# Attention and gated feed-forward on one core: gate and up as two float32r passes, with a new order of the work

## The chip, the core and the metric

The kernel runs on one core of a Trainium2 chip. The time is that of one whole execution in device microseconds, as the median of three runs. The profile comes from one execution: it has one row for each instruction of the engines and queues. PE is the matrix engine (PEld its weight loads), DVE the vector engine, ACT the scalar engine, POOL the general engine; SP only starts DMA transfers here.

## The reference, cut to what matters

```python
def _layernorm(x, axis=-1, eps=1e-05):
    m = jnp.mean(x, axis=axis, keepdims=True)
    v = jnp.var(x, axis=axis, keepdims=True)
    return (x - m) / jnp.sqrt(v + eps)
...
# attention: B, S, D, H, HD = 4, 1024, 128, 16, 8
qkv = x @ Wqkv.T + bqkv
...
q = rms_norm(q, qn_w)
k = rms_norm(k, kn_w)
...
scores = jnp.einsum('bhsd,bhtd->bhst', q, k) * scale
attn = jax.nn.softmax(scores, axis=-1)
out = jnp.einsum('bhst,bhtd->bhsd', attn, v)
...
return out @ Wproj.T + bproj
...
# feed-forward: w_gate, w_up (384, 128), w_down (128, 384), whole numbers from -127 to 127
wg = _dequant(w_gate, x.dtype)   # w_int * (1 / 127)
...
h = jax.nn.silu(gate) * up
return jnp.einsum('bsh,dh->bsd', h, wd)
...
x = L0_attn_x
xn = _layernorm(x, axis=-1)
s = _L0_attn_ref(xn, ...)
g = _silu(_L0_ffn_ref(xn, ...))
x = x + s * g
```

All of it is float32. The four sequences of 1024 tokens give 64 pairs of a sequence and a head, with 1024 by 1024 scores each; that is where the exponentials come from.

## The kernel before, in words

**Units and steps.** The 4096 tokens are cut into eight units of 512 query tokens; units 2b and 2b+1 share sequence b and its keys and values. A unit is 32 steps: four quads of four heads, and for each quad eight tiles of 128 keys. In one step PE makes the scores of four heads for one tile of keys (`score_step`, L726: four float32r matmuls with 32 rows each, for heads have 8 numbers and each is split into a high and a low part, in all four products), ACT takes the exponential of these 128x2048 scores in two instructions (L854, 128x1024 each, "groups"), and PE multiplies the result of the step before with the values (`weigh_v`, L743: four heads in four column strips, in float32). The score banks are a ring of three groups in PSUM: the scores of step n+1 may be written once the first exponential of step n is done.

**The rest rides along.** All other matrix work is cut into pieces, and a plan for each unit says at which step PE runs which piece, always after `score_step` and before the next `weigh_v`: gate and up of the feed-forward (L619, one float32 matmul of 128x512 for each third of the 384 hidden units), down (L613, twelve of 128x128), the projection of the unit before (L625, four), and q, k, v of the unit two ahead (L591, twelve). Every piece writes the one PSUM bank `misc`, so a job's first piece waits until DVE has taken the job before it out (`free`), and DVE waits for a job's last piece (`filled`). A float32 matmul shows as two instructions in the trace, a float32r one as one.

**DVE** does, in the order in which the body of the unit is written: `take_heads` after every eighth step (L1100: it turns the heads' bank, which the next quad's first `weigh_v` must wait for, `o_free`), the taking of each job out of `misc`, the sums and the inverse roots of the q and k norm, the turning of q and k (`transposed_qk`, L980, 16 small transposes for each), their split into parts (`split_transposed`), and x: its statistics, its norm and its turning (`transposed_x`). The x statistics of all later units are made in unit 0 (L884, L894). POOL squares q and k and applies the norm.

**DMA.** q and k go through DRAM to get each head's rows into the strips that PE reads: DVE splits, SP stores (`store_q`, `store_k`), and loads quad by quad when the quad's banks are free (`load_quad`). Keys are stored by units and loaded for the whole sequence, 512 KB a quad, so the load of sequence b waits for the keys of both of its units.

**Start.** Before step 0 comes the prologue: x of two units is normalized and turned on PE, q, k and v of both are made, and the first quad's rows are built without DRAM. Around it PE runs matmuls of the identity (`keep_warm`, L670) whose result nobody reads. POOL multiplies the whole-number weights of the feed-forward by 1/127 (L497).

## Time and profile before

| | |
|---|---|
| median of 3 runs | 601.72 us (596.95 to 605.59) |
| the profiled execution | 597.27 us, its span 595.5 us |
| ACT busy | 508.6 us, 85% |
| PE busy | 537.5 us, 90% |
| DVE busy | 333.5 us, 56% |
| POOL busy | 58.5 us, 10% |
| mean granted clock of PE | 0.972 of full speed |
| first exponential starts, last one ends | 34.59 us, 584.57 us |

A timeline row has its start, its length, the engine, the line, the operation with output and inputs, a count if several equal instructions are merged, and in brackets how long the engine had been idle before and what ended that. PE's matmuls overlap in its pipeline, so the distance between two starts says more of a matmul's price than its length.

### The profile page before, as it was taken

How to read it: one execution, taken by the hardware profiler on the slowest of the kernel's cores; microseconds unless marked ns; L12 is line 12 of the kernel's file. 1: busy time of each engine (PE TensorE's matmuls, PEld its weight loads, DVE VectorE, ACT ScalarE, POOL GpSimd, SP SyncE). 2: the span in 40 equal slices, each digit the busy share in tenths (PEclk: the TensorE clock that was granted, in tenths of full speed). 3: DMA queues.
4: the chain of work that ended last, by engine and by line, in shares of the span. 5: the costliest groups of instructions: out<-in, count | busy, mean ns of one | idle time of the engine just before them, and what ended most of it. 6: DMA issues, size and time to landing. Idle time of an engine off the chain costs nothing.

```text
span 595.5 us, 10187 instructions
## 1 busy us (share of the span) xinstructions
PE 537.5 (90%) x3672; PEld 181.5 (30%) x3672; DVE 333.5 (56%) x921; ACT 508.6 (85%) x568; POOL 58.5 (10%) x182
## 2 busy tenths in 40 slices
PE   3978987999898999998998999998998989899983
PEld 2632332333232333333332333333332223122321
DVE  5785778668774587357762587355563531043012
ACT  0367896999696999998997989998998979999992
POOL 4330000010030001000030001000030000000000
PEclk9989998999897999999998999999999989999997
DMA  7027030001116020211007020211007020010000
GB/s 215 2 96 268 10 107 19 18 20 72 72 61 223 19 91 16 89 37 72 1 35 249 19 90 18 89 37 72 1 22 262 19 89 19 18 37 1 1 1 20
DMA packets 25413, 38.77 MB, mean 65 GB/s; under 512 B 2192, under 2 KB 11280, under 8 KB 25360
## 3 DMA queue, kind: packets, MB, share of 16 engines
q1 hardware_dynamic: 23776, 36.97, 17.7%
q10 hardware_dynamic: 1584, 1.12, 0.6%
q8 instruction: 30, 0.49, 0.3%
q14 instruction: 23, 0.19, 0.1%
HBM read 19.21 MB, written 18.87 MB: 64 GB/s over the span
## 4 chain that ended last, share of the span: by engine, by line
PE 54%; DVE 19%; ACT 8%; issue 8%; DMA 7%; DVEq 2%; ACTq 1%; SPq 1%
PE heads_o L743 25%; PE scores L726 11%; ACT probs L854 8%; PE misc L619 8%; DVE full L980 6%; PE misc L591 3%; PE misc L613 3%; DMA k_rows<-b_parts 3%; DMA q_ring<-q_rows 2%; PE misc L625 2%; DVE heads_t L1100 1%; DMA norm_w<-in_kn_w 1%; DVE b_parts L1017 1%; DVE full L1002 1%; DVE stats L884 1%
## 5 line engine op out<-in xcount | busy, mean ns | idle before, releaser
L854 ACT ACTIVATE probs<-scores 128x1024 f32<-128x1024 f32 x512 | 482.5, 1027 | 52.3 <-PE scores L726 48.9
L743 PE MATMUL heads_o<-probs,v_ring 128*32 128x512 f32 x2048 | 278.8, 617 | 16.8 <-DVE heads_t L1100 9.9
L726 PE MATMUL scores<-q_ring,k_ring 32*128 32x512 f32 x1024 | 132.0, 505 | 12.2 <-DMA q_ring<-q_rows 8.3
L726 PEld LDWEIGHTS scores<-q_ring,k_ring 32*128 32x128 f32 x1024 | 49.8, 184 | 232.2 <-ACT probs L854 189.9
L743 PEld LDWEIGHTS heads_o<-probs,v_ring 128*32 128x32 f32 x2048 | 41.2, 108 | 86.8 <-issue 51.6
L1100 DVE STREAM_TRANSPOSE heads_t<-heads_o 128x512 f32<-128x512 f32 x32 | 22.9, 717 | 69.0 <-PE heads_o L743 68.5
L619 PE MATMUL misc<-xT_ring,w_ffn 128*128 128x512 f32 x96 | 56.6, 673 | 2.4 <-DVE gate L1075 2.4
L613 PE MATMUL misc<-w_ffn,gate 128*128 128x128 f32 x192 | 47.1, 330 | 2.4 <-DVE gate L1075 2.4
L1078 DVE COPY y<-misc 128x512 f32<-128x512 f32 x8 | 5.5, 691 | 62.5 <-PE misc L613 62.5
L591 PE MATMUL misc<-wqkv,xT_ring 128*128 128x128 f32 (+1 forms) x146 | 36.1, 330 | 4.0 <-DVE v_all L1024 3.2
L980 DVE STREAM_TRANSPOSE full<-b_sq 32x128 f32<-32x128 f32 x112 | 33.9, 302 | 5.7 <-POOL b_sq L513 3.9
L613 PEld LDWEIGHTS misc<-w_ffn,gate 128*128 128x128 f32 x192 | 28.8, 190 | 25.9 <-issue 23.2
L980 DVE STREAM_TRANSPOSE full<-a_sq 32x128 f32<-32x128 f32 x96 | 29.0, 302 | 4.1 <-POOL a_sq L513 2.6
L980 DVE STREAM_TRANSPOSE xT_ring<-g_all 32x128 f32<-32x128 f32 x96 | 29.1, 303 | 1.7
L591 PEld LDWEIGHTS misc<-wqkv,xT_ring 128*128 128x128 f32 x146 | 21.8, 189 | 22.5 <-issue 17.7
L519 POOL COPY v_ring<-v_all 128x32 f32<-128x32 f32 x128 | 21.7, 225 | 58.5 <-PE heads_o L743 49.6
L1075 DVE SCALAR_TENSOR_TENSOR gate<-tanh_gate,misc 128x512 f32<-128x512 f32 x24 | 16.5, 688 | 16.5 <-PE misc L619 15.7
L1073 DVE COPY gate<-misc 128x512 f32<-128x512 f32 x24 | 16.4, 682 | 16.0 <-PE misc L619 16.0
L503 POOL TENSOR_TENSOR a_sq<-a_qk 128x256 f32<-128x256 f32 x12 | 7.4, 613 | 144.9 <-DVE v_all L1024 144.9
L619 PEld LDWEIGHTS misc<-xT_ring,w_ffn 128*128 128x128 f32 x96 | 15.1, 198 | 15.3 <-issue 9.6
L503 POOL TENSOR_TENSOR b_sq<-b_qk 128x256 f32<-128x256 f32 x12 | 7.4, 616 | 116.7 <-DVE v_all L1024 116.7
L1068 DVE SCALAR_TENSOR_TENSOR tanh_gate<-tanh_gate,gate 128x512 f32<-128x512 f32 x24 | 17.8, 741 | 1.1
(128 smaller groups left out, 286.5 us busy)
## 6 DMA issues: line engine op xcount, KB each, us to landing
q_ring<-q_rows SPq DMA_DIRECT2D x31, 256.0 KB, 2.9
k_ring<-k_rows SPq DMA_DIRECT2D x15, 512.0 KB, 4.7
k_rows<-a_parts SPq DMA_DIRECT2D x8, 512.0 KB, 3.3
q_rows<-a_parts SPq DMA_DIRECT2D x8, 512.0 KB, 3.5
k_rows<-b_parts SPq DMA_DIRECT2D x8, 512.0 KB, 3.6
q_rows<-b_parts SPq DMA_DIRECT2D x8, 512.0 KB, 3.8
x_all<-in_x SPq DMA_DIRECT2D x8, 256.0 KB, 7.7
out<-joined_x SPq DMA_DIRECT2D x8, 256.0 KB, 2.3
```

Of the source, the lines that this page charges most:

```text
L519: return nc.gpsimd.tensor_copy(v_ring[:, q, t, :, 0:HD], src.rearrange("p (h d) -> p h d", d=HD))
L591: return nc.tensor.matmul(bank[:, some], xT_ring[:, u % XT_SLOTS, t * P:(t + 1) * P], wqkv[:, some], start=start, stop=True)
L613: last = nc.tensor.matmul(misc[:, t * D:(t + 1) * D], gate[:, c, t * P:(t + 1) * P], w_ffn[:, 2, c * D:(c + 1) * D], start=c == 0, stop=c ...
L619: last = nc.tensor.matmul(misc_ap, w, xT_ring[:, i % XT_SLOTS, :], start=True, stop=True)
L726: last = nc.tensor.matmul(scores[:, (g + j // 2) % SRING, j % 2, :], k_ring[rows, q, t * P:(t + 1) * P].bitcast(F32R), q_ring[rows, q, :]. ...
L743: last = nc.tensor.matmul(heads_o[j * VW:(j + 1) * VW, :], v_ring[:, q, t, j, :], probs[:, (2 * n + j // 2) % PRING, j % 2, :], start=t == ...
L854: nc.scalar.activation(probs[:, g % PRING, :, :], scores[:, (i * GROUPS + g) % SRING, :, :], ACT.Exp, scale=SCORE_SCALE).then_inc(probs_re ...
L980: nc.vector.transpose(out.rearrange("p (t s) -> p t s", t=T)[b:b + VW, :, a:a + VW], tiles[a:a + VW, :, b:b + VW])
L1068: nc.vector.scalar_tensor_tensor(tanh_gate[:, arg, :], tanh_gate[:, arg, :], 1.0, gate[:, arg, :], ALU.add, ALU.mult)
L1073: nc.vector.tensor_copy(gate[:, arg, :], misc_ap).then_inc(free, 1)
L1075: nc.vector.scalar_tensor_tensor(gate[:, arg, :], tanh_gate[:, arg, :], 0.5, misc_ap, ALU.mult, ALU.mult).then_inc(free, 1)
L1100: return nc.vector.transpose(heads_t[:].rearrange("p b m -> p (b m)"), heads_o[:])
```

## The change

**Gate and up.** The weights stay the whole numbers that they are, in float32r; x is split into a high part (x rounded to float32r) and a low part (x minus the high part), by `parts_of_x`. Gate and up are then two float32r passes each, low and high, added up in PSUM; the factor 1/127 moves into the instruction with which DVE takes the result out. The two passes of a job may lie in different steps (`halves`) or in one (`whole`).

**Order.** Each unit has a new plan. A unit now begins with q, k, v of the unit two ahead; gate, projection and up come in its middle, down at its end. The turnings, norms and splits on DVE have steps of their own, chosen one by one; x's statistics are made a unit at a time. The split of q and k is two DVE instructions instead of three. Two turnings of unit 0 and 1 (`kT`, `qT`) are on PE.

**Keys by halves.** Each quad's keys are loaded as two transfers of 256 KB, one for each unit's keys, with a semaphore of their own for the second half, waited for at the quad's fifth tile. The store of the output comes later in SP's order.

**Prologue.** The bias rows come first on PE, for both units; of the repeated identity matmuls (8, 6 and 6 repeats before) one run of 4 repeats stays; ACT takes over squares and copies of the first unit and the conversion of the weights, which POOL did; POOL's large memset moves ahead.

The general path (for weights that would make the exponentials unsafe) is extended and not taken here; at the end, whether it is needed now also depends on the size of the weights, by a maximum on DVE and a 1x1 matmul in the last unit.

```diff
-PIECES = {"gate": 1, "up": 1, "kD": 1, "kT": 1, "proj": T, "qkv": 3, "down": HC * T}
+PIECES = {"gate": 2, "up": 2, "kD": 1, "kT": 1, "qT": 1, "proj": T, "qkv": 3, "down": HC * T, "check": 1}
...
+def halves(name, step):
+    return [(step + 2 * c + k, name, c, k) for c in range(HC) for k in range(2)]
...
+def whole(name, step):
+    return [(step + c, name, c, k) for c in range(HC) for k in range(2)]
...
-GATES = [(0, "gate", 0, 0), (1, "gate", 1, 0)] + PROJ + [(4, "gate", 2, 0)]
-MIXED = GATES + qkv_pieces(5) + whole("up", (17, 18, 19)) + spread("down", 0, (1,) * 12, 20)
-SECOND_PLAN = Plan(MIXED, (6, 12, 38), rms=(17, 18, 19, 20, 21), k_turn=23, q_turn=13, x_norm=26,
-                   x_turn=(27, 28, 29, 30))
-PREP_PLAN = Plan(MIXED, (6, 12, 38), rms=(17, 18, 19, 20, 21), k_turn=22, q_turn=6, x_norm=10,
-                 x_turn=(11, 12, 13, 14))
-LAST_PLAN = Plan(GATES + whole("up", (6, 8, 10)) + spread("down", 0, (1,) * 12, 11), (6, 12, 16), q_turn=6)
...
+QKV = [(0, "qkv", 0, 0), (1, "qkv", 0, 1), (1, "qkv", 0, 2)] + [
+    (2 + 3 * (t - 1) + k, "qkv", t, k) for t in range(1, T) for k in range(3)]
...
+def ffn_from(step):
+    return (halves("gate", step)[:4] + [(step + 4, "gate", 2, 0), (step + 4, "gate", 2, 1)]
+            + spread("proj", 0, (2, 2), step + 5) + halves("up", step + 7))
...
+FIRST_PLAN = Plan([(2, "kD", 1, 0), (3, "kT", 1, 0)] + whole("gate", 5) + [(10, "qT", 1, 0)] + whole("up", 12)
+                  + spread("down", 0, (2, 2, 1, 2, 2, 1, 2), 15)
+                  + [(22 + 2 * t + min(k, 1 if t < T - 1 else 2), "qkv", t, k) for t in range(T) for k in range(3)],
+                  None, (13, 15, 17), sums=((25, 0), (27, 1), (29, 2)), x_stats=11, x_rsqrt=(12, 13, 15, 15), x_norm=20,
+                  x_turn=(22, 23, 25, 26), x_parts=29)
+SECOND_PLAN = Plan(QKV + [(11, "kT", 2, 0)] + ffn_from(12) + spread("down", 0, (2, 2, 1, 2, 2, 1, 2), 25),
+                   3, (32, 35, 37), sums=((4, 0), (8, 1), (10, 2), (11, 3)), rms=(12, 14, 16, 18),
+                   k_turn=(21, 22, 24, 25), k_split=26, q_turn=(9, 10, 12, 13), q_split=17,
+                   x_stats=5, x_rsqrt=(6, 6, 6, 6), x_norm=27, x_turn=(28, 29, 30, 31), x_parts=30)
+PREP_PLAN = Plan(QKV + ffn_from(11) + spread("down", 0, (2, 1, 2, 1, 2, 1, 2, 1), 24),
+                 3, (30, 33, 35), sums=((4, 0), (8, 1), (10, 2), (11, 3)), rms=(12, 13, 14, 16),
+                 k_turn=(18, 20, 21, 24), k_split=25, q_turn=(2, 3, 3, 5), q_split=6,
+                 x_stats=9, x_rsqrt=(11, 11, 13, 13), x_norm=25, x_turn=(26, 27, 28, 29), x_parts=30)
+LAST_PLAN = Plan(halves("gate", 0) + spread("proj", 0, (1, 1, 1, 1), 6) + halves("up", 10)
+                 + spread("down", 0, (1,) * 12, 16), 3, (8, 12, 16), q_turn=(2, 3, 4, 5), q_split=7, x_parts=29)
+FINAL_PLAN = Plan(halves("gate", 0) + spread("proj", 0, (1, 1, 1, 1), 6) + halves("up", 10)
+                  + spread("down", 0, (1,) * 12, 16) + [(29, "check", 0, 0)], 3, (8, 12, 16))
+LAST_TANH_Y_GROUP, LAST_G2_STEP, W_MAX_STEP = 58, 30, 11
+Q1_STEPS = {4: (0, 1), 5: (2,), 6: (3,), 8: (4,)}
+X2_STATS_STEP, X2_NORM_STEP, X2_TURN, X0_PARTS_STEP = 9, 16, (17, 18, 18, 19), 2
...
+            def load_k(b, q, half):
+                some = slice(half * UNIT, (half + 1) * UNIT)
+                src = k_rows[b, QUAD * q:QUAD * (q + 1), :, :, :, some].rearrange("h d c r s -> (h d c r) s")
+                sp.dma_start(k_ring[:, q, some], src).then_inc((kq_loaded, k2_loaded)[half][q], 16)
...
-                if i > 0:
+                if i == UNITS - 1:
                     store_out(i - 1)
-                if i == UNITS - 1:
                     return
                 if i == 1:
                     store_k(2)
+                    sp.wait_ge(k_stored, 3 * K_STORED)
                 store_q(i + 1)
                 sp.wait_ge(q_stored, (i + 2) * Q_STORED)
+                load_quad(i + 1, 0)
+                if i > 0:
+                    store_out(i - 1)
+                load_quad(i + 1, 1)
+                load_quad(i + 1, 2)
+                if 0 < i < UNITS - 2:
+                    store_k(i + 2)
                 if i % 2:
-                    if i + 2 < UNITS:
-                        store_k(i + 2)
-                        sp.wait_ge(k_stored, (i + 3) * K_STORED)
-                    for q in range(QUADS):
-                        load_quad(i + 1, q)
-                else:
-                    for q in range(QUADS):
-                        if q == QUADS - 1 and 0 < i < UNITS - 2:
-                            store_k(i + 2)
-                        load_quad(i + 1, q)
+                    sp.wait_ge(k_stored, (i + 3) * K_STORED)
+                    for q in range(QUADS - 1):
+                        load_k((i + 1) // 2, q, 1)
+                load_quad(i + 1, QUADS - 1)
+                if i % 2:
+                    load_k((i + 1) // 2, QUADS - 1, 1)
...
+                    if (name, arg, piece) == ("gate", 0, 0):
+                        pe.wait_ge(x_split, i + 1)
                     w = w_ffn[:, 0 if name == "gate" else 1, arg * P:(arg + 1) * P]
-                    last = nc.tensor.matmul(misc_ap, w, xT_ring[:, i % XT_SLOTS, :], start=True, stop=True)
+                    part = x_lo[:] if piece == 0 else x_hi[:]
+                    last = nc.tensor.matmul(misc_ap, w.bitcast(F32R), part.bitcast(F32R), start=piece == 0, stop=piece == 1)
...
-            bias(0)
-            bias(1)
-            keep_warm(8, first_qkv[0])
...
-            keep_warm(6, first_qkv[2])
+            keep_warm(4, first_qkv[2])
...
+                elif t == T and i % 2 == 0:
+                    pe.wait_ge(k2_loaded[q], k2_landed(q, i))
...
+            act.wait_ge(ffn_loaded, FFN_DMAS * 16)
+            nc.scalar.activation(w_ffn[:].bitcast(F32R), w_int, ACT.Copy).then_inc(w_ready, 1)
...
+            def high_part(m, ws, src):
+                return nc.vector.tensor_scalar(ws.parts[:, m, 0, :].bitcast(F32R), src, norm_w[:, m:m + 1], None, ALU.mult)
+            def low_part(m, ws, src):
+                return nc.vector.scalar_tensor_tensor(ws.parts[:, m, 1, :], src, norm_w[:, m:m + 1], ws.parts[:, m, 0, :],
+                                                      ALU.mult, ALU.subtract)
...
+            def parts_of_x(u):
+                if u < 2:
+                    dve.wait_ge(xT_copied, u + 1)
+                x_t = xT_ring[:, u % XT_SLOTS, :]
+                nc.vector.tensor_copy(x_hi[:].bitcast(F32R), x_t)
+                dve.drain()
+                nc.vector.tensor_tensor(x_lo[:].bitcast(F32R), x_t, x_hi[:], ALU.subtract).then_inc(x_split, 1)
...
-                    nc.vector.tensor_copy(gate[:, arg, :], misc_ap).then_inc(free, 1)
+                    nc.vector.tensor_scalar(gate[:, arg, :], misc_ap, W_SCALE, None, ALU.mult).then_inc(free, 1)
```

Three places of the new order on which the prediction rests. First PE in a unit of the middle (unit 2), around gate. L726 and L823 are the scores, L743 and L840 the heads, L619 and L694 gate or up, L625 the projection. Before:

```order
L726 MATMUL scores<-q_ring,k_ring 128x512 x4
L619 MATMUL misc<-xT_ring,w_ffn 128x512
L743 MATMUL heads_o<-probs,v_ring 32x512 x4
L726 MATMUL scores<-q_ring,k_ring 128x512 x4
L619 MATMUL misc<-xT_ring,w_ffn 128x512
L743 MATMUL heads_o<-probs,v_ring 32x512 x4
L726 MATMUL scores<-q_ring,k_ring 128x512 x4
L625 MATMUL misc<-wproj,post_room 128x128 x2
```

Now:

```order
L823 MATMUL scores<-q_ring,k_ring 128x512 x4
L694 MATMUL misc<-x_lo,w_ffn 128x512
L840 MATMUL heads_o<-probs,v_ring 32x512 x4
L823 MATMUL scores<-q_ring,k_ring 128x512 x4
L694 MATMUL misc<-x_hi,w_ffn 128x512
L840 MATMUL heads_o<-probs,v_ring 32x512 x4
L823 MATMUL scores<-q_ring,k_ring 128x512 x4
L694 MATMUL misc<-x_lo,w_ffn 128x512
```

One float32 matmul in one step has become one float32r pass in each of two steps.

Second DVE in the same unit, around the turning of the first quad's heads (L1100, L1223), for which PE waits. `full<-b_sq` is the turning of q, `a_qk` and `v_all` take a job of q, k, v out. Before:

```order
L980 STREAM_TRANSPOSE full<-b_sq 32x4x32 x4
L1023 TENSOR_TENSOR a_qk<-misc,bqkv_b 128x256
L1024 TENSOR_TENSOR v_all<-misc,bqkv_b 128x128
L980 STREAM_TRANSPOSE full<-b_sq 32x4x32 x4
L1100 STREAM_TRANSPOSE heads_t<-heads_o 128x512
L1105 RECIPROCAL denom_r<-heads_t 128x16
L1107 TENSOR_TENSOR post_room<-heads_t,denom_r 128x16x8
```

Now:

```order
L1088 STREAM_TRANSPOSE full<-b_sq 32x4x32 x4
L1118 TENSOR_SCALAR b_parts<-full,norm_w 128x512
L1122 SCALAR_TENSOR_TENSOR b_parts<-full,norm_w,b_parts 128x512
L1138 TENSOR_TENSOR a_qk<-misc,bqkv_b 128x256
L1139 TENSOR_TENSOR v_all<-misc,bqkv_b 128x128
L1223 STREAM_TRANSPOSE heads_t<-heads_o 128x512
L1228 RECIPROCAL denom_r<-heads_t 128x16
```

The four transposes that stood right ahead of the heads are gone from there; only the taking of one job stands between.

Third SP's queue at the end of unit 1, where the keys of the next sequence are stored and loaded; in brackets the semaphores that an issue waits for. Before:

```order
L370 DMA k_rows<-b_parts 128x2x512 [waits k_stored,k_split,q_stored]
L370 DMA k_rows<-b_parts 128x2x512
L389 DMA k_ring<-k_rows 128x1024 [waits probs_used,k_stored]
L384 DMA q_ring<-q_rows 128x512
L389 DMA k_ring<-k_rows 128x1024 [waits probs_used]
```

Now:

```order
L441 DMA k_ring<-k_rows 128x512 [waits probs_used,q_stored]
L435 DMA q_ring<-q_rows 128x512
L452 DMA out<-joined_x 128x4x128 [waits out_ready]
L441 DMA k_ring<-k_rows 128x512 [waits probs_used]
L435 DMA q_ring<-q_rows 128x512
L441 DMA k_ring<-k_rows 128x512 [waits probs_used]
L435 DMA q_ring<-q_rows 128x512
L421 DMA k_rows<-b_parts 128x2x512 [waits k_stored,k_split]
L421 DMA k_rows<-b_parts 128x2x512
L441 DMA k_ring<-k_rows 128x512 [waits k_stored]
```

The first halves of three quads and their queries now stand ahead of the store of the sequence's second keys, and only the second halves behind it.

## Rows read from the trace of the kernel before

**Rows 1.** Busy times by unit (5 and 6: two units); columns: stretch, its length, PE, PEld, DVE, ACT, POOL, PEclk, DMA

```profile
34.59:112.20 77.61, 66.51 (x443) 21.34 (x444) 56.36 (x197) 62.20 (x68) 1.84 (x3) 0.93 0.26 96
112.20:181.80 69.60, 64.95 (x448) 21.13 (x448) 52.08 (x143) 62.38 (x69) 10.90 (x33) 0.98 0.16 60
181.80:318.00 136.20, 130.57 (x904) 43.09 (x904) 82.62 (x218) 124.88 (x136) 14.00 (x44) 0.97 0.19 68
318.00:452.50 134.50, 129.19 (x904) 42.80 (x904) 76.46 (x198) 124.86 (x137) 13.99 (x44) 0.99 0.19 67
452.50:521.00 68.50, 61.90 (x434) 18.46 (x434) 22.20 (x47) 61.81 (x69) 1.26 (x8) 0.98 0.19 69
521.00:584.60 63.60, 59.09 (x425) 17.41 (x424) 15.73 (x28) 62.46 (x70) 0.00 (x0) 1.00 0.03 10
```

**Rows 2.** Waits of ACT and PE; columns: waiter, releaser, sum us, times, longest

```profile
ACT probs L854 <- PE scores L726: 48.9, 47, 4.7
...
PE heads_o L743 <- DVE heads_t L1100: 9.9, 9, 3.6
```

**Rows 3.** Timeline of ACT in unit 7

```profile
525.37 1.94 ACT L854 ACTIVATE probs<-scores 128x1024 f32<-128x1024 f32 x2
...
527.19 0.63 ACT L794 ACTIVATE tanh_gate<-gate 128x512 f32<-128x512 f32 x1
...
571.63 12.94 ACT L854 ACTIVATE probs<-scores 128x1024 f32<-128x1024 f32 x14
```

**Rows 4.** Timeline of PE in steps of units 0 and 1

```profile
49.41 1.12 PE L619 MATMUL misc<-xT_ring,w_ffn 128*128 128x512 f32 x2
...
50.47 1.06 PE L743 MATMUL heads_o<-probs,v_ring 128*32 128x512 f32 x8
...
118.91 0.71 PE L625 MATMUL misc<-wproj,post_room 128*128 128x128 f32 x4
...
119.55 1.06 PE L743 MATMUL heads_o<-probs,v_ring 128*32 128x512 f32 x8
...
162.51 0.51 PE L726 MATMUL scores<-q_ring,k_ring 32*128 32x512 f32 x4
...
162.95 0.49 PE L613 MATMUL misc<-w_ffn,gate 128*128 128x128 f32 x2
...
163.37 1.06 PE L743 MATMUL heads_o<-probs,v_ring 128*32 128x512 f32 x8
...
164.36 0.51 PE L726 MATMUL scores<-q_ring,k_ring 32*128 32x512 f32 x4
```

**Rows 5.** Timeline of PE where unit 4 begins

```profile
319.20 0.51 PE L726 MATMUL scores<-q_ring,k_ring 32*128 32x512 f32 x4 [1.77 <-DMA q_ring<-q_rows]
```

**Rows 6.** Timeline of the prologue, DVE and PE

```profile
7.98 1.40 DVE L894 TENSOR_SCALAR rs_x<-mv 128x8 f32<-128x8 f32 x1
...
12.25 2.14 DVE L902 TENSOR_SCALAR g_all<-x_all,mv,ln_r 128x128 f32<-128x128 f32 x8
...
14.14 3.78 PE L670 MATMUL scores<-ident 128*128 128x128 f32 x16
...
15.76 2.43 DVE L1152 SCALAR_TENSOR_TENSOR shrink<-bound 128x1 f32<-128x1 f32 x1 [0.47 <-issue]
...
19.56 4.11 PE L591 MATMUL scores<-wqkv,xT_ring 128*128 128x384 f32 x12
...
23.94 0.42 DVE L914 TENSOR_REDUCE rs_t<-a_sq 128x32 f32<-128x256 f32 x1 [0.16 <-ACT a_sq L804]
...
34.03 0.50 PE L726 MATMUL scores<-q_ring,k_ring 32*128 32x512 f32 x4
```

**Rows 7.** Busy times of the first steps, columns as in rows 1

```profile
36.60:39.00 2.40, 2.33 (x12) 0.52 (x12) 1.79 (x9) 1.76 (x2) 0.00 (x0) 0.50 0.99 376
```

**Rows 8.** Timeline of PE, the first heads

```profile
36.67 1.94 PE L743 MATMUL heads_o<-probs,v_ring 128*32 128x512 f32 x8 [0.50 <-ACT probs L854]
```

**Rows 9.** Group of DVE instructions by line: busy us, mean ns, idle us before

```profile
L1017 DVE TENSOR_TENSOR a_parts<-full,a_parts 128x512 f32<-128x512 f32 x8 | 5.5, 692 | 0.6
```

More of the change, by code:

```diff
@@ L61 @@
 W_SCALE = 1.0 / 127.0
+W_LIMIT = 4095.5
 SCORE_SCALE = HD ** -0.5
@@ L1200, in _ @@
                 x_sums(range(u * T, (u + 1) * T))
-            x_rsqrt(range(2 * T))
+            for piece in range(4):
+                x_rsqrt(range(2 * T), piece)
             norm_x(0)
@@ new lines, in body @@
+                    if i == 1:
+                        for piece in RMS2_STEPS.get(n, ()):
+                            if piece == 0:
+                                sums_step(T - 1, 2)
+                                dve.drain()
+                            else:
+                                rms_step(piece, 2)
+                    for step, t in plan.sums:
+                        if step == n:
+                            sums_step(t, i + 2)
+                            if t == T - 1:
+                                dve.drain()
@@ new lines, in body @@
+                    if n == plan.k_split:
+                        split_transposed(1, i + 2)
+                    if i + 3 < UNITS:
+                        if n == plan.x_stats:
+                            x_sums(range((i + 3) * T, (i + 4) * T))
+                        for piece, step in enumerate(plan.x_rsqrt):
+                            if step == n:
+                                x_rsqrt(range((2 if i == 0 else i + 3) * T, (i + 4) * T), piece)
+                        if n == plan.x_norm:
+                            norm_x(i + 3)
+                            dve.drain()
+                        for a, step in enumerate(plan.x_turn):
+                            if step == n:
+                                transposed_x(i + 3, a)
```

409 lines of the change are left out of this document (246 added, 163 removed).

## The prediction

> **What bounds the kernel now.** I start with the windows by unit [rows 1]. ACT is busy for about 62 us in every unit, whether that takes 63.6 or 77.6 us; PE's time moves with the unit. Next is ACT's price without a wait. In unit 7 it runs back to back [rows 3]: 14 exponentials take 12.94 us and two take 1.94, so one costs 11.0/12 = 0.917 us and a step of two 1.835. A tanh is 0.63. With 512 exponentials and 32 tanh the floor between the first and the last exponential is 469.4 + 20.2 = 489.6 us, 61.2 a unit. The units add up to 550.0, which is 60.4 above it. The waits say what fills that: 48.9 us are ACT waiting for scores, 47 times, up to 4.7 us [rows 2]. So PE, or whoever holds it, sets the time wherever a unit exceeds 61.2.
>
> PE's steps come from starts in its timeline [rows 4]. From scores to the piece is 0.44 us (162.51 to 162.95), one 128x128 piece 0.42 (to 163.37), from the heads to the next scores 0.99 (to 164.36). A step without a piece is thus 1.42 to 1.43, with one small piece 1.85: just ACT's pace. Two small pieces are 0.64 (118.91 to 119.55), a step of 2.06, 0.23 above ACT. A whole float32 gate or up is 1.06 (49.41 to 50.47), a step of 2.48, 0.65 above. When ACT ends an exponential, PE writes the next scores, 0.51 long, while ACT has another 0.917 to do; less some 0.13 for the hand-overs, which I estimate, PE may be 0.28 late once without a wait. Each tanh on ACT gives it 0.63 more.
>
> Three more stalls show. A unit that begins a sequence waits 1.77 us for its queries from DRAM [rows 5], three times (units 2, 4, 6). PE waits for DVE to turn the heads nine times, 9.9 us in all, at most 3.6 [rows 2]. And the first scores start at 34.03 [rows 6].
>
> **Gate and up.** Six float32 matmuls a unit at 1.06 become twelve float32r passes. No row has a float32r matmul with 128 rows and 512 columns, so its price is bounded. Below: 0.22, what a second pair of small pieces adds in a step (0.64 − 0.42). Above: 0.53, half a float32 one, if the second pass saves nothing over half; and 1.06 if float32r gains nothing at 128 rows. I take 0.42, since the nearest row, the four float32r score matmuls of the same 512 columns [rows 4], passes in 0.44 for all four. A step with one pass is then 1.84, ACT's pace; one with both passes goes like a pair of small pieces, 2.06. Six excesses of 0.65 a unit go, 3.9 us, 31 over eight units, less what a tanh gave back before.
>
> **New order.** The order shows gate as single passes in consecutive steps, projection in pairs, and DVE with only a job's taking ahead of the heads. Per unit, excess over the 61.2 floor:
> Unit 0 has three tanh only, a floor of 60.6. Its six double passes and five double downs give 11 × 0.23 = 2.5; the turns on PE 0.3; cold first steps 2.2 (below); 0.5 each for the first rows and for DVE's extra load. 66.6 instead of 77.6.
> Unit 1: five doubles of down and one of qkv, 6 × 0.23 = 1.4, less the 0.28 lag, plus heads and turns 0.5: 62.8 instead of 69.6.
> Units 2 to 5: the run of downs at the end, 4 × 0.23 + 4 × 0.015 − 0.28 = 0.7; one qkv double 0.23; heads 0.3 (DVE's 9.9 us over 32 turns is 0.3 a turn, of which I keep a quarter, four times). The projection's pairs and the double pass of the last gate are paid by the tanh beside them. 62.4 each, 249.6 instead of 270.7.
> Unit 6 has no qkv and only single pieces: 61.5 instead of 68.5. Unit 7 has a floor of 61.8 with one tanh more: 62.1 instead of 63.6.
> Sum 502.6 against 550.0, a gain of 47.4 us. The 10.9 us after the last exponential I leave: the check of the weights is a 1x1 matmul at step 29, beside ACT's work.
>
> **DVE** is what this rests on. It gets the splitting of x (two 128x512 operations, 0.69 each by the nearest row [rows 9], 1.4 a unit) and each unit's own x statistics, which unit 0 did for all. It loses one of three operations in each split of q and k, also 0.69 [rows 9]. In a unit of the middle it goes from 41 us busy (82.62/2 of 68.1 [rows 1], a share of 0.61) to some 46 in 62.4 (0.74: 1.4 for x, about 4 for statistics and roots, less 0.7): more load in a shorter time, so I charge nothing only because at each turn of the heads and each job's end the new order leaves it done in time, by my walk with the rows' durations (closest: the first up, 0.13 us to spare). Its scale by 1/127 sits inside the taking that was there.
>
> **Keys by halves.** First halves and queries are in SP's order ahead of the store of the second keys, so the 1.77 us wait and the cold clock behind it (about 1.2) go in units 2, 4 and 6: this is inside the sums above. The added wait is on PE at a quad's fifth tile; behind it stand all scores and so ACT. The second half is needed some 8 us into the unit and should land before the unit begins. If it is late, units 2, 4 and 6 pay; by the wait it replaces, 3 × 1.77, about 5 us, which I leave in the range. The later store of the output holds queries behind it that are needed 16 us on: nothing.
>
> **Prologue.** In [rows 6] PE's identity matmuls from 14.14 and the bias rows put the first q, k, v at 19.56, though x is normalized by 14.39 (12.25 + 2.14). Now they follow the turning directly. Two short DVE operations are long there (L894 1.40, L1152 2.43, for 8 numbers and one): both beside POOL work that moves away; I take 1.2 and 2.3 off. q, k, v then start at about 14, the last sum (23.94, done 24.36) at about 18.2. From there to the scores nothing changes but one DVE operation less for each of q and k, 1.0 in all, and PE runs colder, 1 to 2 back. The weights' conversion on ACT costs nothing: ACT has no exponential before 34.59, and what waits for it is the first gate. The first exponential goes from 34.59 to about 28.5, a gain of 6 (bounds 4: the POOL neighbours stay, and 7.5: no cold cost).
>
> **A rule against the change.** In the first steps the granted clock was 0.50 [rows 7], 1.2 of 2.4 GHz, and the heads there took 1.94 us [rows 8] instead of 1.06 [rows 4], although identity matmuls ran before. With fewer of them I double the loss, from 1.1 to 2.2 us, which is in unit 0; where PE had steps of only small pieces, in unit 7, the clock stayed at 1.00 [rows 1], so I see no reason for a loss later. The Trainium skill, "TensorE: Matmul & The Clock Gate", Part 1, says that the engine is throttled by default and that activity releases it, which would make less PE work cost clock; the trace agrees for the start, and unit 7 does not show it for the loop. By it the steps after the second would be cold too, at 1.94 − 1.06 = 0.9 us each for the heads: a few us that stay within the range below.
>
> **Sum.** 595.5 − 47.4 − 6.0 = 542.1 span, 543.9 with the 1.77 us outside it. The profiled execution (597.27) lies 0.75% under the median, so 548 us. By the bounds: a pass at 0.22 gives nothing more, since ACT sets the pace, apart from the doubles, some 3 us; prologue and rounding 3 us; small waits of 1 us a unit give 8 more. The forecast's own range is 535 to 558.
>
> **Rivals.**
> 1. DVE or the queues late in part. For: nine head turns were late before, and DVE's share rises. Against: what stood ahead of the heads is moved away. If half of the 31 turns are late by 1.1 us (the mean of the nine), 17 us more: 565, between 558 and 575.
> 2. The pass at half of float32, 0.53, or 0.63 with its weight load open: each of the ten single steps of a unit is 0.11 to 0.21 above ACT's pace, some 1.3 to 1.9 us a unit with the doubles: 10 to 15 us, about 560.
> 3. The change does not do what it says: float32r on 128 rows costs as much as float32, 1.06. Then there are twelve excesses of 0.65 a unit, a third of it paid by the tanh and the lag: 5 us a unit, 40 in all: 588.
> 4. Slower: each turn of the heads waits for DVE. PE holds all scores behind it, so a late turn goes into the time whole. To use up the 54 us it must be late by more than 1.75 us on all 31 turns; at the longest seen, 3.6 [rows 2], 31 of them add 112: 660. For: DVE is a queue in order, and an operation of it that waits for a late `filled` holds the heads behind it. Against: in [rows 2] only nine of 32 were late, with the turning of q just ahead.
> 5. Better than 535: PE's doubles are hidden wholly and the prologue gains 8.
>
> **How the numbers follow.** Forecast 0.62, rival 1 0.15, rival 2 0.10, rival 3 0.05, rival 4 0.03, rival 5 0.05. The predicted time is the forecast's, 548. The range takes the forecast, rivals 1 and 2, and leaves rivals 3 to 5 out: 534 to 572. Two per cent, 12 us, is about what a measurement of this kernel can tell from none; faster is below 590. All but rival 4 and half of rival 3 lie there: faster 0.94, within 0.03, slower 0.03.
>
> **What would show it.** Right: ACT's waits for scores under 10 us in all; units 1 to 6 within 64 us; single passes 0.4 us apart from the heads; the first exponential before 30 us; no wait of PE for `q_ring` at a unit's start. Wrong: a wait of PE for heads turned by DVE at many quads (rivals 1, 4), passes of 0.6 (rival 2) or 1.06 (rival 3), a wait for the second half of the keys at the fifth tile, or a granted clock of 0.50 beyond the first steps.

## The result and the profile after

The changed kernel takes 545.74 us, the median of ten runs (544.17 to 546.63), against 598.18 for the kernel before (ten runs, 593.43 to 605.59): a ratio of 0.912, with a 95% interval of 0.909 to 0.915. The forecast was 548. The profiled execution took 544.44 us; its span is 542.6, against 595.5 before, so 52.9 came off the span.

First the windows by unit, columns as in [rows 1]. These stretches are cut within 0.1 us of the start of every 64th exponential.

```profile
27.53:93.45 65.92, 59.90 (x448) 20.71 (x448) 46.29 (x140) 61.85 (x68) 3.58 (x12) 1.00 0.33 113
93.45:157.12 63.67, 61.71 (x457) 21.22 (x454) 48.50 (x139) 61.83 (x70) 11.66 (x32) 1.00 0.27 96
157.12:220.59 63.47, 61.66 (x455) 21.32 (x455) 46.66 (x133) 61.94 (x69) 6.21 (x14) 1.00 0.18 63
220.59:283.00 62.41, 61.57 (x457) 21.25 (x453) 45.49 (x129) 61.57 (x68) 10.12 (x30) 1.00 0.24 81
283.00:345.36 62.36, 61.56 (x457) 21.22 (x453) 45.45 (x129) 61.56 (x68) 6.22 (x14) 1.00 0.18 64
345.36:407.79 62.43, 61.62 (x457) 21.25 (x453) 36.40 (x89) 61.57 (x68) 10.11 (x30) 1.00 0.23 81
407.79:469.13 61.34, 59.04 (x434) 18.55 (x430) 22.90 (x48) 61.22 (x69) 1.27 (x8) 1.00 0.15 48
469.13:531.00 61.87, 58.38 (x426) 18.18 (x426) 17.48 (x32) 61.85 (x70) 0.00 (x0) 1.00 0.03 10
```

ACT's busy time, fourth after the length, is now the unit's length but for 4.1 us in unit 0, 1.5 to 1.8 in units 1 and 2, and at most 0.9 later. Before, it was about 62 of 63.6 to 77.6 [rows 1]. (The stretches there were cut a little off the units. By every 64th exponential the kernel before has 77.6, 72.4, 68.0, 67.3, 67.2, 67.3, 66.8 and 63.5, with the same sum, and the changed kernel 66.0, 63.5, 63.6, three of 62.4, 61.2 and 61.9. The unit times below are cut in this way.) The loop went from 550.0 to 503.5 us, the prologue from 34.59 to 27.53, and the rest behind the last exponential from 10.9 to 11.6.

The waits of ACT for scores, which were 48.9 us in 47 waits [rows 2]; PE's waits ahead of the heads that the view puts under "issue"; and PE's waits ahead of a gate or up for DVE to take an up out:

```profile
ACT probs L967 <- PE scores L823: 5.8, 11, 1.5
...
PE heads_o L840 <- issue: 1.2, 2, 0.9
...
PE misc L694 <- DVE gate L1198: 1.3, 4, 0.4
```

PE's wait for the turning of the heads, 9.9 us in nine waits in [rows 2], does not stand under that name any more, but it is not wholly gone. The two waits under "issue" are of that kind: PE starts 0.1 us after DVE has turned the heads, in unit 0 and, after a wait of 0.30, in unit 2 (160.61, shown further down).

```profile
79.61 0.72 DVE L1223 STREAM_TRANSPOSE heads_t<-heads_o 128x512 f32<-128x512 f32 x1
...
80.43 1.06 PE L840 MATMUL heads_o<-probs,v_ring 128*32 128x512 f32 x8 [0.93 <-issue]
```

In PE's timeline of unit 3 a single pass and a double one stand side by side, to be read against [rows 4]:

```profile
248.80 0.50 PE L694 MATMUL misc<-x_hi,w_ffn 128*128 128x512 f32 x1
249.23 1.06 PE L840 MATMUL heads_o<-probs,v_ring 128*32 128x512 f32 x8
...
251.01 0.50 PE L694 MATMUL misc<-x_lo,w_ffn 128*128 128x512 f32 x1
251.35 0.40 PE L694 MATMUL misc<-x_hi,w_ffn 128*128 128x512 f32 x1
251.67 1.06 PE L840 MATMUL heads_o<-probs,v_ring 128*32 128x512 f32 x8
```

A pass costs 0.43 (248.80 to 249.23), two in a step 0.66 (251.01 to 251.67). At the start of unit 4, where [rows 5] had 1.77 us of idle time, the scores follow the heads without any:

```profile
281.52 1.06 PE L840 MATMUL heads_o<-probs,v_ring 128*32 128x512 f32 x8
282.52 0.50 PE L823 MATMUL scores<-q_ring,k_ring 32*128 32x512 f32 x4
...
283.37 1.06 PE L840 MATMUL heads_o<-probs,v_ring 128*32 128x512 f32 x8
284.36 0.51 PE L823 MATMUL scores<-q_ring,k_ring 32*128 32x512 f32 x4
```

The prologue, row by row against [rows 6]:

```profile
7.29 0.17 DVE L1008 TENSOR_SCALAR ln_x<-mv 128x8 f32<-128x8 f32 x1
...
13.60 4.99 PE L652 MATMUL scores<-wqkv,xT_ring 128*128 128x384 f32 x12
...
13.72 0.22 DVE L1274 SCALAR_TENSOR_TENSOR shrink<-bound 128x1 f32<-128x1 f32 x1 [0.52 <-issue]
...
17.96 0.41 DVE L1028 TENSOR_REDUCE rs_t<-a_sq 128x32 f32<-128x256 f32 x1
...
26.93 0.51 PE L823 MATMUL scores<-q_ring,k_ring 32*128 32x512 f32 x4 [0.17 <-DVE q_ring L1155]
```

The two drawn-out DVE operations went from 1.40 and 2.43 us to 0.17 and 0.22 (the first writes another tile now). The matmuls of q, k, v start at 13.60 instead of 19.56 and take 4.99 instead of 4.11, and the last sum ends at 18.4 instead of 24.4.

### The profile page after: what moved, and what is told of

Its sections match the earlier page's. It is cut to its first block, busy times and chain, and to the rows that moved or that the text cites. A ratio compares the mean times of both kernels' runs of the same rounds, so it can differ in the third digit from the quotient of the medians.

```text
span 542.6 us, 10244 instructions
## 1 busy us (share of the span) xinstructions
PE 512.0 (94%) x3658; PEld 179.8 (33%) x3658; DVE 331.4 (61%) x921; ACT 505.3 (93%) x573; POOL 60.8 (11%) x181
## 4 chain that ended last, share of the span: by engine, by line
PE 39%; ACT 29%; issue 21%; DVE 8%; DVEq 1%; ACTq 0%; DMA 0%
ACT probs L967 28%; PE heads_o L840 18%; PE scores L823 8%; PE misc L685 4%; PE misc L694 3%; PE misc L652 1%; PE scores L767 1%; PE misc L700 1%; DVE post_room L1244 1%; DVE full L1088 1%; ACT tanh_y L902 1%; PE scores L652 1%; DVE tanh_gate L1191 1%; DVE gate L1198 1%; DVE joined_x L1249 1%
## 5 line engine op out<-in xcount | busy, mean ns | idle before, releaser
L840 PE MATMUL heads_o<-probs,v_ring 128*32 128x512 f32 x2048 | 272.7, 604 | 8.7 <-ACT probs L967 6.0
L823 PE MATMUL scores<-q_ring,k_ring 32*128 32x512 f32 x1024 | 129.6, 495 | 5.7 <-ACT probs L967 4.8
L823 PEld LDWEIGHTS scores<-q_ring,k_ring 32*128 32x128 f32 x1024 | 49.1, 181 | 220.0 <-ACT probs L967 178.1
L840 PEld LDWEIGHTS heads_o<-probs,v_ring 128*32 128x32 f32 x2048 | 41.1, 107 | 56.8 <-ACT probs L967 29.8
L1223 DVE STREAM_TRANSPOSE heads_t<-heads_o 128x512 f32<-128x512 f32 x32 | 23.0, 717 | 55.1 <-PE heads_o L840 54.9
L685 PE MATMUL misc<-w_ffn,gate 128*128 128x128 f32 x192 | 40.0, 312 | 0.7 <-DVE gate L1198 0.7
L578 POOL COPY v_ring<-v_all 128x32 f32<-128x32 f32 x128 | 24.9, 248 | 70.3 <-PE heads_o L840 60.8
L1088 DVE STREAM_TRANSPOSE full<-b_sq 32x128 f32<-32x128 f32 x96 | 29.0, 303 | 1.9 <-POOL b_sq L572 0.2
L1196 DVE TENSOR_SCALAR gate<-misc 128x512 f32<-128x512 f32 x24 | 16.6, 692 | 19.0 <-PE misc L694 18.6
L694 PE MATMUL misc<-x_lo,w_ffn 128*128 128x512 f32 x48 | 24.0, 499 | 1.8 <-DVE gate L1198 1.3
L1201 DVE TENSOR_SCALAR y<-misc 128x512 f32<-128x512 f32 x8 | 5.5, 692 | 32.4 <-PE misc L685 32.4
L1088 DVE STREAM_TRANSPOSE full<-a_sq 32x128 f32<-32x128 f32 x80 | 24.2, 302 | 1.4
L694 PE MATMUL misc<-x_hi,w_ffn 128*128 128x512 f32 x48 | 22.8, 474 | 0.0
```

Of the source, the lines that this page charges most:

```text
L578: return nc.gpsimd.tensor_copy(v_ring[:, q, t, :, 0:HD], src.rearrange("p (h d) -> p h d", d=HD))
L685: last = nc.tensor.matmul(misc[:, t * D:(t + 1) * D], gate[:, c, t * P:(t + 1) * P], w_ffn[:, 2, c * D:(c + 1) * D], start=c == 0, stop=c ...
L694: last = nc.tensor.matmul(misc_ap, w.bitcast(F32R), part.bitcast(F32R), start=piece == 0, stop=piece == 1)
L823: last = nc.tensor.matmul(scores[:, (g + j // 2) % SRING, j % 2, :], k_ring[rows, q, t * P:(t + 1) * P].bitcast(F32R), q_ring[rows, q, :]. ...
L840: last = nc.tensor.matmul(heads_o[j * VW:(j + 1) * VW, :], v_ring[:, q, t, j, :], probs[:, (2 * n + j // 2) % PRING, j % 2, :], start=t == ...
L1088: nc.vector.transpose(out.rearrange("p (t s) -> p t s", t=T)[b:b + VW, :, a:a + VW], tiles[a:a + VW, :, b:b + VW])
```

## The experiments

Each kernel ran beside the kernel before. Where one is set against the changed kernel, the medians are compared: 545.74, and 545.71 when it ran again in the last group. Loop times come from one profile each, from the first exponential to the last; the changed kernel's is 503.5. The part behind the last exponential lies between 10.5 and 13.0 us over the profiles, so a difference of 1 or 2 us in one profile's span says little.

The kernels ran in three groups: first `fp32_gates`, `before_f32r`, `k_whole` and `warm_back`, then `whole_gates`, `heads_late`, `stats_unit0` and `tuned`, then the rest with the changed kernel. In the first two groups the changed kernel itself did not run. The kernel before had 600.05, 598.19 and 597.08 us there. For differences of 2 or 3 us this matters: by their ratios to the kernel before, `k_whole` (0.913) and `warm_back` (0.912) cannot be told from the changed kernel (0.912), and what is said of them rests on the medians across groups and on the profiles.

**Gate and up in float32 again, in the new order.**

```diff
-part = x_lo[:] if piece == 0 else x_hi[:]
-last = matmul(misc_ap, w.bitcast(F32R), part.bitcast(F32R), start=piece == 0, stop=piece == 1)
+if piece == 1:
+    last = matmul(misc_ap, w, xT_ring[:, i % XT_SLOTS, :], start=True, stop=True)
```

> The changed kernel with one part undone: gate and up are one float32 pass each again, in the step of their second half; the step of their first half has no piece. Order, keys by halves and prologue stay, and so does the splitting of x on DVE. Theory 1, the prediction's: a step with a whole float32 piece is 2.48 us against ACT's 1.835, and the empty step before it can give back only the 0.28 that the score groups allow. That is 0.37 a job, 2.2 us a unit, a part of it paid by the tanh: 12 to 18 us in all, 558 to 564. Rival: the new order made the gain, and float32 in an empty neighbourhood costs nothing: under 551.

560.12 us, ratio 0.934 (0.931 to 0.937): 14.4 above the changed kernel, as theory 1 had it. Units 3 to 5 take 64.2 instead of 62.4, so a job leaves 0.30 us where 0.37 was expected. PE's timeline:

```profile
191.13 1.12 PE L694 MATMUL misc<-xT_ring,w_ffn 128*128 128x512 f32 x2
192.19 1.06 PE L840 MATMUL heads_o<-probs,v_ring 128*32 128x512 f32 x8
193.18 0.51 PE L823 MATMUL scores<-q_ring,k_ring 32*128 32x512 f32 x4
```

The piece is 1.06 again. The empty step ahead of it cannot pay for it, since PE may not run ahead of ACT by more than the score groups let it.

**The two passes alone, in the kernel before.** DVE's two operations on x go to step 30 of the unit before (step 2 for the first unit), the factor 1/127 into the takings.

```diff
-last = matmul(misc_ap, w, xT_ring[:, i % XT_SLOTS, :], start=True, stop=True)
+for n, part in enumerate((x_lo[:], x_hi[:])):
+    last = matmul(misc_ap, w.bitcast(F32R), part.bitcast(F32R), start=n == 0, stop=n == 1)
...
+if i == 0 and n == 2: parts_of_x(0)
+if i + 1 < UNITS and n == 30: parts_of_x(i + 1)
```

> The kernel before with one part of the change alone: gate and up as two float32r passes in the step that each had, weights as whole numbers, and DVE's splitting of x at step 30 of each unit (step 2 for the first). Its order, its keys loaded whole and its prologue stay. Theory 1: a step falls from 2.48 to 2.06 us, 0.42 six times a unit: 2.5 us a unit, 20 in all, less up to 7 for what DVE's 1.1 us a unit delay: 578 to 585. Rival: DVE is the limit in that order and the extra work on it turns into waits for the heads: above 590.

587.52 us, ratio 0.980 (0.977 to 0.983): 12.5 less than the kernel before in its group (600.05), short of the 15 to 22 of theory 1 and more than the rival's. The profile is of the fastest of the five runs, 579.64; the others took 587.5 to 588.8. In it unit 0 stays at 77.5 us: PE waits there 3.58 us for heads that DVE turns, as before, and 3.44 for the next queries from DRAM, where the kernel before waited 2.27. So the passes are worth 12 to 14 us in either order, about a quarter of the gain.

**Both passes in one step, from unit 1 on.**

```diff
-return [(step + 2 * c + k, name, c, k) for c in range(HC) for k in range(2)]
+return [(step + 2 * c + 1, name, c, k) for c in range(HC) for k in range(2)]
```

> The changed kernel with both float32r passes of a gate or up job in the step of the second half, and none in the step of the first (units 1 to 7; unit 0 had it so). Theory 1, the lag rule: such a step is 2.06, 0.23 above ACT's pace, and the empty one ahead of it gives back up to 0.28; nothing is left, and the time stays within 2 us of the changed kernel's (544 to 548). With float32 in the same places 0.65 was above, and 0.37 was left. Rival: spreading the passes over two steps was worth the whole 0.23 each time, five or six times a unit: 1.2 to 1.4 us a unit, 8 to 10 in all, 554 to 556.

545.45 us, ratio 0.911 (0.905 to 0.918): no difference, theory 1. Units 3 to 5 are at 62.3 to 62.4. A step that is 0.23 too long costs nothing behind an empty one, one that is 0.65 too long costs 0.30. So 0.23 to 0.35 us of lateness are paid from elsewhere; the prediction's lag was 0.28, and the tanh may have paid a part.

**Three turnings of q right ahead of the heads.**

```diff
-q_turn=(2, 3, 3, 5), q_split=6,   # PREP_PLAN
+q_turn=(6, 7, 7, 7), q_split=8,
```

> The changed kernel with the turning of q in units 2 to 5 at steps 6, 7, 7, 7 (before: 2, 3, 3, 5) and its split at step 8: DVE has three turnings, 3.8 us, right ahead of the first quad's heads, four times in the program. Theory 1: the heads' bank comes free about 3.4 us after PE wants it, less the 0.28 lag: PE and with it ACT wait some 3 us in each of these four units, 12 us in all, 555 to 560; the waits stand under heads_o and heads_t. Rival: PE has pieces and scores enough, and ACT two groups, to work on meanwhile: under 550.

567.11 us, ratio 0.947 (0.940 to 0.954): 21.4 above the changed kernel, almost twice what theory 1 gave. The waits are as expected: 14.1 us in four, up to 3.5. But the four units grow by 5.0 to 5.8 each. PE's timeline, and the windows of that place with their columns as in [rows 1]:

```profile
180.76 1.21 PE L840 MATMUL heads_o<-probs,v_ring 128*32 128x512 f32 x8 [3.51 <-DVE heads_t L1223]
181.89 0.80 PE L823 MATMUL scores<-q_ring,k_ring 32*128 32x512 f32 x4
...
183.35 1.84 PE L840 MATMUL heads_o<-probs,v_ring 128*32 128x512 f32 x8
```

```profile
180.00:182.00 2.00, 1.24 (x12) 0.29 (x12) 1.76 (x5) 0.00 (x0) 0.00 (x0) 0.89 0.00 0
182.00:184.00 2.00, 2.00 (x10) 0.89 (x14) 1.82 (x6) 1.26 (x2) 0.00 (x0) 0.50 0.00 0
184.00:186.00 2.00, 2.00 (x18) 0.52 (x10) 0.44 (x5) 1.00 (x2) 0.00 (x0) 0.76 0.85 317
```

About 1 us into the work behind 3.5 us without a matmul the granted clock falls to 0.50, the lower of its two levels, and the heads of the next step take 1.84 instead of 1.06. The clock falls so behind all four waits. The rest of the price goes with it: 22.5 us over the four units for 14.1 of waits, 1.6 to one. This is read from the rows; no run holds the clock while the waits stay. The kernel before shows the same at its longest wait:

```profile
98.02 1.94 PE L743 MATMUL heads_o<-probs,v_ring 128*32 128x512 f32 x8 [3.58 <-DVE heads_t L1100]
```

**The statistics of x for units 4 to 7 back in unit 0.**

```diff
+if i == 0 and n in (22, 23): x_sums(range((4 if n == 22 else 6) * T, (6 if n == 22 else 8) * T))
+if i == 0 and n == 24:
+    for first in (4, 6):
+        for piece in range(4): x_rsqrt(range(first * T, (first + 2) * T), piece)
...
-if n == plan.x_stats:
+if i == 0 and n == plan.x_stats:
...
-if step == n:   # x_rsqrt
+if i == 0 and step == n:
```

> The changed kernel with the statistics of x for units 4 to 7 back in unit 0, at its steps 22 to 24, as the kernel before had them, and not in units 1 to 4. Theory 1: some 10 us of DVE's work in three steps of 1.85 hold up the turning of the heads at step 24 and the taking of q, k, v: unit 0 grows by 4 to 8 us, the later units gain nothing, since DVE holds nothing up there: 549 to 554. Rival: DVE has room for it even in unit 0: under 548.

553.54 us, ratio 0.925 (0.919 to 0.932): 7.8 more, theory 1. Unit 0 takes 74.4 instead of 66.0, of the 77.6 that it had before; no other unit is shorter by more than 0.1. DVE's timeline shows the statistics and the turning of x standing ahead of the heads:

```profile
79.74 1.64 DVE L997 BATCH_NORM_STATS2 stats<-x_all 128x6 f32<-128x128 f32 x8
...
81.45 0.64 DVE L1000 BATCH_NORM_AGGREGATE mv<-stats 128x2 f32<-128x6 f32 x8
...
82.17 1.25 DVE L1088 STREAM_TRANSPOSE xT_ring<-g_all 32x128 f32<-32x128 f32 x4
83.43 0.72 DVE L1223 STREAM_TRANSPOSE heads_t<-heads_o 128x512 f32<-128x512 f32 x1
```

**Keys behind the store of the second keys.**

```diff
 if i % 2 == 0:
     load_k(i // 2, q, 0)
+    load_k(i // 2, q, 1)
...
 store_q(i + 1)
+if i % 2:
+    store_out(i - 1)
+    if i < UNITS - 2: store_k(i + 2)
+    sp.wait_ge(k_stored, (i + 3) * K_STORED)
+    for q in range(QUADS): load_quad(i + 1, q)
...
-    for q in range(QUADS - 1): load_k((i + 1) // 2, q, 1)
```

> The changed kernel with one part undone: the keys of a quad are loaded behind the store of the sequence's second keys, both halves then (still two transfers). Theory 1: the wait at the start of units 2, 4 and 6 is back, 1.77 us each, and with it the cold steps behind it, 1.2 each: 9 us, 555; PE waits for q_ring or k_ring there, and nowhere else. Rival: with the new order the second keys are stored early enough that nothing waits: under 548.

Each quad's queries are loaded with its first half, so they stand behind that store too. 548.32 us, ratio 0.913 (0.910 to 0.916): by the medians 2.6 more, at the rival's edge; in the loop 3.8 (507.3). PE's waits at the start of units 2 and 4:

```profile
159.84 0.51 PE L827 MATMUL scores<-q_ring,k_ring 32*128 32x512 f32 x4 [1.88 <-DMA q_ring<-q_rows]
...
287.21 0.51 PE L827 MATMUL scores<-q_ring,k_ring 32*128 32x512 f32 x4 [0.98 <-DMA q_ring<-q_rows]
```

Unit 2 waits 1.88 us, unit 4 0.98 and unit 6 not at all; in the kernel before these waits were 2.45, 1.77 [rows 5] and 1.78. So the rest of the change had already taken off a part. Both halves still went as transfers of their own here; what one transfer of 512 KB would add was not tried.

**The identity matmuls back.**

```diff
+keep_warm(8, heads_o[:])           # ahead of the turning of x
...
-keep_warm(4, first_qkv[2])
+keep_warm(6, first_qkv[2])
...
+keep_warm(6, first_qkv[2])         # ahead of the first scores
```

> The changed kernel with the identity matmuls as before: 8 repeats ahead of the turning of x, 6 instead of 4 ahead of the first rows, and 6 ahead of the first scores. Theory 1: the 8 repeats stand in the way of the turning, 3.8 us at the cold clock of the start, of which about 1 is spent waiting for x anyway: the first exponential at about 30 instead of 27.5, the time 548 to 549; the clock of the first steps is no better for it. Rival, by which the matmuls warm the engine: the first steps and the prologue's matmuls are quicker, and the time is the same or less, 543 to 546.

548.19 us, ratio 0.912 (0.909 to 0.915): by the medians 2.5 more than the changed kernel, theory 1. The 16 matmuls (8 repeats, each two rows of the trace) run from 11.61 to 15.4, the turning of x starts at 15.18 instead of 11.71, and the first exponential comes at 30.75 instead of 27.53. What the rival says is there as well, only smaller: behind them the first half of the turning takes 0.68 instead of 1.12 us and q, k, v 4.11 instead of 4.99, and unit 0 takes 65.2 instead of 66.0 (the clock of its first steps is 1.00 in both profiles).

**The conversion of the weights back on POOL.**

```diff
+pool.wait_ge(ffn_loaded, FFN_DMAS * 16)
+nc.gpsimd.tensor_scalar(w_ffn[:].bitcast(F32R), w_int, 1.0, None, ALU.mult).then_inc(w_ready, 1)
...
-act.wait_ge(ffn_loaded, FFN_DMAS * 16)
-nc.scalar.activation(w_ffn[:].bitcast(F32R), w_int, ACT.Copy).then_inc(w_ready, 1)
```

> The changed kernel with the conversion of the weights back on POOL (3.1 us there) instead of ACT. If a POOL operation of that size holds up DVE's short operations beside it, as at 15.76 in the kernel before, a DVE operation of 0.15 to 0.4 us that starts beside it is drawn out to where POOL's ends, the sums behind it come later, and the first exponential comes up to 2.4 us later: 546 to 548. Rival, by which the long operations of before had another cause: no DVE operation is drawn out, 544 to 546.

546.04 us, ratio 0.914 (0.909 to 0.918), against 545.71 of the changed kernel in the same group: too little to tell by the time. The mechanism is plain in the timeline of DVE and of POOL:

```profile
14.42 2.82 DVE L1274 SCALAR_TENSOR_TENSOR shrink<-bound 128x1 f32<-128x1 f32 x1 [0.52 <-issue]
```

```profile
14.34 3.13 POOL L558 TENSOR_SCALAR w_ffn<-gate 128x1152 fp32r<-128x1152 int32 x1 [1.72 <-DMA bproj_b<-in_bproj]
```

An operation on one number per partition takes 2.82 instead of 0.22 us and ends 0.2 us before POOL's. The taking of the first v starts at 18.04 instead of 15.67 (0.7 of it had come before, with the normalizing of x at 10.93 instead of 10.21), and the first exponential at 30.32 in this profile.

**Four moves, and then two of them.** The changed kernel's ACT still waits in units 0 to 2.

```diff
-FIRST_PLAN = Plan([(2, "kD", 1, 0), (3, "kT", 1, 0)] + whole("gate", 5) + [(10, "qT", 1, 0)] + whole("up", 12)
+FIRST_PLAN = Plan([(2, "kD", 1, 0), (3, "kT", 1, 0)] + halves("gate", 5) + [(11, "qT", 1, 0)] + whole("up", 12)
...
-None, (13, 15, 17),   # the steps of the gate's tanh, unit 0
+None, (15, 18, 22),
...
-k_turn=(21, 22, 24, 25)                                               # unit 1
+k_turn=(21, 22, 23, 25)
-x_turn=(22, 23, 25, 26)                                               # unit 0
+x_turn=(21, 22, 25, 26)
-x_turn=(28, 29, 30, 31)                                               # unit 1
+x_turn=(28, 29, 29, 30)
```

> The changed kernel with four small moves where its trace still shows ACT waiting: in unit 0 gate as single passes at steps 5 to 10 (three double steps less, 0.7 us) and the turning of x one step earlier ahead of the heads at step 24 (0.9); in unit 1 one turning of k a step earlier, ahead of the taking of the last up (0.9), and the turning of x a step earlier ahead of the first q, k, v of unit 2 (0.6). If each wait goes and none comes in its place: 3 us less than the changed kernel, 542 to 543. Rival: DVE is late at the next place instead, and the time stays at 545 to 547.

548.27 us, ratio 0.917 (0.910 to 0.923): 2.5 worse than the changed kernel, where neither theory had more than 547. Unit 2 fell from 63.6 to 62.6, unit 1 went from 63.5 to 63.8, and unit 0 rose from 66.0 to 70.5. There ACT's tanh waits for DVE to take the gate out, with all exponentials queued behind:

```profile
48.21 0.63 ACT L898 ACTIVATE tanh_gate<-gate 128x512 f32<-128x512 f32 x1 [1.59 <-DVE gate L1196]
...
54.82 0.63 ACT L898 ACTIVATE tanh_gate<-gate 128x512 f32<-128x512 f32 x1 [2.23 <-DVE gate L1196]
```

Only the two moves of `x_turn` were kept. The changed kernel ran beside them, and a variant with 6 identity matmuls ahead of the first scores.

> The changed kernel with two moves alone: the turning of x one step earlier in unit 0 (ahead of the heads at step 24) and in unit 1 (ahead of the first q, k, v of unit 2). In the run with four moves these two took away a wait of 0.9 us and 1.1 us of unit 2; the gates, which cost unit 0 some 4.5 there, stay as they were. Expected: 2 us less than the changed kernel, 543 to 544. Rival: the waits come back at the next turn of the heads: no difference.

> The same, with 6 repeats of the identity matmul back behind the turning of the first rows, where PE otherwise waits for the first scores' rows. In six of the eight profiles so far with no repeats there, the granted clock fell to 0.50 to 0.69 in the steps at 30 to 34 us and the first exponential or the first steps came about 1 us later. If PE's idle time there is what lowers the clock: up to 1 us less than without, and a clock of 1.00 there. Rival: the clock falls or not whatever stands there, and the time is that of the run above.

> The changed kernel once more, beside the three below on the same chip: 544 to 547, as before.

The changed kernel took 545.71 us again (544.70 to 545.78). With two moves it is 542.83 (541.43 to 544.08), ratio to the kernel before 0.909 (0.905 to 0.912): 2.9 us less, the fastest version here. What goes is the wait of 0.93 for the heads in unit 0 (80.43, shown above) and these two at the start of unit 2, in the changed kernel's timeline of PE:

```profile
159.85 0.46 PE L652 MATMUL misc<-wqkv,xT_ring 128*128 128x128 f32 x2 [0.77 <-DVEq L1094]
160.61 1.06 PE L840 MATMUL heads_o<-probs,v_ring 128*32 128x512 f32 x8 [0.30 <-issue]
```

Unit 2 takes 62.6 instead of 63.6. Unit 0 takes 66.8 in this profile, the slowest of the six runs, with a granted clock of 0.50 at 30 to 34 us. With the identity matmuls the time was 545.92 (541.69 to 548.35), no better, and its profile has a granted clock of 0.57 at 26 to 30 us and 0.85 at 30 to 34. The rival holds for the clock: it fell there or not, whatever stood there. (The expectation's count was off. Of the seven profiles before it without repeats there, five had the clock at 0.50 to 0.69 at 30 to 34 us; `before_f32r`, which has the repeats, had 0.57.)

## Why the prediction was right

**The floor** of 489.6 us held, and the units came out as they were summed from it: 66.6, 62.8, four of 62.4, 61.5 and 62.1 forecast; 66.0, 63.5, 63.6, three of 62.4, 61.2 and 61.9 measured. Loop 502.6 against 503.5. In unit 0 there is luck in this: the 2.2 us of cold first steps were not there in this profile, and the other terms, 3.8 above the floor of 60.6, came to 5.4.

**The step from the span to the median** was too large. The span came to 542.6 for 542.1. The 0.75% put on top of it came from a median of three runs; over ten runs the profiled execution before lies 0.15% under the median, and the one after 0.24%. With 0.24% the prediction's 543.9 would have become 545.2.

**The float32r pass** at 0.42, taken from the score group with the same 512 columns, is 0.43; a pair 0.66 for 0.64. Rivals 2 and 3 are out by these rows.

**The gates' term was mis-sized.** "Six excesses of 0.65 a unit go, 3.9 us, 31 over eight units" is 14.4 us in the new order and 12.5 in the old one. The total stood because the units were summed from ACT's floor, not from what was taken away. In the old kernel the same microseconds were lost to several things in turn, so taking out one of them lets the next one show: in unit 0 the passes alone gained nothing.

**DVE** held in the main: 45.5 us busy in a middle unit for 46 forecast, and gate or up waits for it 0.5 us at most. But what was put at nothing is not quite nothing: in units 0 to 2 ACT waits 0.90, 0.90 and 0.58 us for scores behind work of DVE that is late (the heads, an up, the turning of x), and two moves on DVE brought 2.9 us. The statistics moved out of unit 0 were carried only as its smaller sum; their own worth is 7.8 us. Rival 4's mechanism is real, since the late turnings cost 21.4, but its price as given there was too low: a turn late by 3.5 us "goes into the time whole" and then costs 0.6 of itself again, with the clock at 0.50.

**Keys by halves** were put at three times 1.77 plus 1.2, 9 us, and were over-sized. In the kernel before, ACT's waits there are 5.3, 3.0 and 1.75 us: the lower clock followed in units 2 and 4, and in unit 6 it stayed at 1.00. Undone, the halves cost 2.6 in the time and 3.8 in the loop; the waits were 1.88, 0.98 and none.

**Prologue**: first exponential at 28.5 forecast, 27.53 in this profile and 28.63 in the repeat. The identity matmuls and POOL's conversion are shown by their undoing, though POOL's does not reach the time clearly; the memset beside the first drawn-out operation was not moved back. The cold first steps, put at 2.2 us, depend on the run: the clock was 1.00 at 26 to 38 us in one profile of the changed kernel and 0.56 to 0.58 at 26 to 34 in the other, where unit 0 took 66.3 us, 0.3 more.

Undone one by one, in the loops of the profiles, the passes give 15.8 us, the statistics 8.9 and the keys 3.8, together 28.5 of 46.5. The remaining 18 belong to the rest of the new order: the turnings of q ahead of the heads, the doubles laid beside the tanh, q, k, v first. These were not separated, and effects that overlap need not add up. What the record shows of them are waits of ACT in the kernel before that the changed kernel does not have: 3.81 us in unit 1 and 2.89 in unit 6, behind PE waiting for DVE to take an up out, 0.9 in each of units 2 to 5 behind the heads, and 2.36 in unit 0 for queries from DRAM, 12.7 in all. With the passes alone (`before_f32r`) they are still there: 2.73, 3.90, four of 0.81, and 2.91. The first of them, before:

```profile
154.55 1.12 PE L619 MATMUL misc<-xT_ring,w_ffn 128*128 128x512 f32 x2 [2.36 <-DVE gate L1075]
...
157.98 1.94 ACT L854 ACTIVATE probs<-scores 128x1024 f32<-128x1024 f32 x2 [3.81 <-PE scores L726]
```

## What to carry to other kernels

Sum a unit from the floor of the engine that should bound it, plus what each step leaves above the pace: that gave the loop to 0.2% here, with some luck in unit 0, where the removed parts as they were sized (31 us for gate and up, 9 for the keys) came to 14.4 and 2.6. Work that is off the bounding engine costs nothing until it stands ahead of something that engine needs: ask for each operation in an in-order queue what is next behind it. After moving work, look for the next place where the queue is late before taking the move as a gain; one of four moves here, gate in unit 0, cost more than the others brought.
